# Key norms by a Gram product and by accumulating squares, a rounded context, and one more plain tile pair

## The chip, the cores and the metric

The kernel runs on one core of a Trainium2 chip. The metric is the device time of one execution in microseconds, as the median of several runs. Five engines work side by side, each in its own order: TensorE (PE, with its weight loads as PEld), VectorE (DVE), ScalarE (ACT), GpSimd (POOL), and SyncE (SP), which issues DMAs. They wait for one another through semaphores.

## What is computed

A decoder layer: self attention, cross attention, a feed-forward part, each followed by a layer norm of the sum. The change is in the cross attention, which attends from 16 x 56 tokens to 16 contexts of 1500 rows with 16 heads of 128:

```python
q = rmsnorm((hidden_states @ Wq).reshape(B, Sq, H, D), gq)
k = rmsnorm((encoder_hidden_states @ Wk).reshape(B, Skv, H, D), gk)
v = (encoder_hidden_states @ Wv).reshape(B, Skv, H, D)
scores = jnp.einsum('bqhd,bkhd->bhqk', q, k) / np.sqrt(D)
attn = jax.nn.softmax(scores, axis=-1)
out = jnp.einsum('bhqk,bkhd->bqhd', attn, v)
return out.reshape(B, Sq, H * D) @ Wo
```

Here `rmsnorm` divides by the root of the mean square over the 128 entries of a head and multiplies by a gain.

## The kernel before

The query path folds the key weight into the queries (`wkT`, `q_prime`), so scores are the product of a context row with a folded query, and the keys themselves are needed only for their norms: the score of a key is scaled by `rk`, the inverse root of its mean square. All products of float32 operands are made as three passes with rounded parts (`three`, lines 1417 to 1421): high x high, high x low, low x high.

The cross attention runs in phases, one per batch, through `each_phase`; a phase has 24 steps `j`, twice (halves `h`, eight heads each) over twelve tiles `t` of 125 context rows. Each engine has the same loop over phases and steps, with its work at fixed places of a step, so the order of the work on an engine is the order of the lines of its `body`. Things that belong to an earlier step lag behind by fixed numbers of steps: shifts by 14, exponentials by 15, denominators by 17, low parts of the probabilities by 18, the product with the context (`xa_o_ps`) by 21.

In step `j` of a phase TensorE makes, in this order: the keys of the next batch for four heads into one bank of a ring of three (`project_k(ph, j, 0)`), the scores of tile `t` (`xa_s_ps`, two banks), at t = 9 the denominator of the half before (`closes`, lines 1476 and 1478: the second product needs `den_lo`), at t = 1 and 2 the turn and spread of the maximum, four more heads of keys (`project_k(ph, j, 1)`), and one tile of the product with the context: three passes when the tile is split, one plain float32 product (line 1510, in two parts) for the tiles of a pair that is not (`PAIR_SPLITS`). A bank of keys may be written anew when `squared` says so: the first bank of step j waits for the second one of step j - 2, the second bank of step j for the first one of step j - 1.

ScalarE's step: the rounded context of the next batch (`split_high`, `ctxT_hi`, every fourth step), the square of the first bank into `sq` (line 1226), `gmax` at t = 2, the logarithm and reciprocal of the denominator at t = 9 (lines 1236, 1238; they wait for line 1478), the exponentials of a pair of tiles at odd steps (`probs`, line 1248, and again rounded into `p_hi`, line 1250, if the pair is split), `nat_hi` at steps 17 and 21, then the second bank: two heads squared with the accumulator (line 1266, an activation and a read of the accumulator), two into `sq` (line 1267), and `den_hi` at t = 7.

VectorE's step: the scores times `rk` out of the bank (line 1336), the sums of the squares of the step before (line 1349, six heads), the running maximum (line 1357), the shift of a pair (line 1375), and at t = 9 three corrections of the denominator and the output (lines 1388 to 1394).

GpSimd's step: `den_lo` at t = 8 (waits for `den_hi`), `ctxT_lo` every fourth step (waits for `ctxT_hi`), refinement of `rk`, the shift of a pair's scores at t = 0, the running denominator (line 1170), the low part of the probabilities of a split pair (line 1184), the low part of the context (`nat_r`, line 1190), and `q_lo`.

Of the kernel before, what the change touches and what calls it, by code (L numbers as in the profile page):

```python
# [522 lines left out]
def query_path(nc, outer, a, ident, gains, x1T_hi, x1T_lo, qo, wk_parts, xq_lo, wk_in, ctxT_in, wk_loaded, ctxT_loaded,  # L523
# [5 lines left out]
    with ctx:  # L529
# [117 lines left out]
        def gpsimd(pool):  # L647
# [4 lines left out]
            for v in range(V):  # L652
# [11 lines left out]
                if v in PART_AT:  # L664
# [3 lines left out]
                                       ).then_inc(wq_lo_ready, 1)  # L668

# [67 lines left out]
        path = Arrays()  # L737
        path.sync, path.tensor, path.gpsimd, path.scalar, path.vector = sync, tensor, gpsimd, scalar, vector
# [208 lines left out]
def cross_attention(nc, a, qo, wk_parts, ctxT_in, ctxT_lo, probs, probs_r, wk_in, wk_loaded, ctxT_loaded, vo, vo_loaded,  # L947
# [6 lines left out]
    with ctx:  # L954
# [32 lines left out]
        qmax = sb("xa_qmax", [QW, QC], F32R)  # L987
        k_ps = ctx.enter_context(nc.psum_tensor("xa_k_ps", [P, 3, 512], F32))
# [28 lines left out]
        def squares(ph, j):  # L1017

            if ph.b == -1:
                return scores[0:KP, KT + 4 * (j % 2):KT + 4 * (j % 2) + 3, :, :].rearrange("p s h q -> p (s h q)")[:, 0:UH * XD]  # L1020
            return sq[:, j % 2, :]
# [7 lines left out]
        k_done, squared, summed = sem("xa_k_done"), sem("xa_squared"), sem("xa_summed")  # L1029
# [22 lines left out]
        def _(sp):  # L1052
# [13 lines left out]

            def body(ph):
                if ph.within(0, 13):
                    for c in range(4):
                        load_part(ph, c)  # L1070
# [20 lines left out]
                if ph.b == -1:  # L1091
                    mlp.store_parts(sp)
# [824 lines left out]
```

## Time and profile before

| | us |
|---|---|
| median of 3 runs | 1323.13 |
| lowest and highest run | 1322.19, 1323.25 |
| span of the profiled execution | 1321.1 |
| cross attention, keys only (before the first scores) | 153 to 187 |
| phase 0 | 187 to 243 |
| fourteen like phases, about 66.45 each | 243 to 1173 |
| scores without keys, output and feed-forward part | 1173 to 1321 |

The median lies 2.0 us above the profiled span. In a timeline a line has the start in us from the span's beginning, the duration, engine, line, operation, out<-in with names, the shape, a count, and in brackets how long the engine stood idle before it and what ended that. An engine starts the next instruction before the last has ended, so what an instruction costs in a row of them is the distance of the starts, not its duration. TensorE's ends are modelled; its starts are used. The granted clock is 1.00 (2.4 GHz) in all the stretches used.

### The profile page before, as it was taken

What the parts mean: (1) busy time and instruction counts of PE and PEld (TensorE: products, weight loads), DVE (VectorE), ACT (ScalarE), POOL (GpSimd) and SP (SyncE); (2) the same over time, 40 slices, a digit from 0 to 9 for tenths busy, and PEclk for the clock granted to TensorE, in tenths of its full rate; (3) what the DMA queues carried; (4) which work ended last, traced back from release to release, by engine and by line L of the source; (5) the groups of instructions that cost most, each with busy time, mean ns of one, the idle gap of its engine ahead of it and who ended that gap; (6) DMA issues with size and microseconds to landing.
All of it is one profiled execution on the core that took longest, in us unless ns stands there. A gap on an engine that the chain in (4) does not pass through costs nothing.

```text
span 1321.1 us, 21768 instructions
## 1 busy us (share of the span) xinstructions
PE 1290.7 (98%) x6516; PEld 1059.3 (80%) x6516; DVE 1155.3 (87%) x1777; ACT 1074.3 (81%) x3171; POOL 1089.0 (82%) x922
## 2 busy tenths in 40 slices
PE   8989999999999999999999999999999999999998
PEld 5767677788888888888888888888888888878787
DVE  5866689999999999999999999999999999997755
ACT  2667788899999999999999999999899999973442
POOL 5644452989999999999999999999999999999840
PEclk9989999999999999999999999999999999999999
DMA  7140230101010101010101010101010101030300
GB/s 254 46 160 1 80 136 13 36 13 36 13 36 12 36 12 36 13 36 13 36 13 36 13 36 13 35 13 36 13 36 10 38 9 40 1 112 1 115 24 29
DMA packets 27845, 54.12 MB, mean 41 GB/s; under 512 B 2816, under 2 KB 22400, under 8 KB 25936
## 3 DMA queue, kind: packets, MB, share of 16 engines
q1 hardware_dynamic: 26736, 52.38, 11.8%
q8 instruction: 52, 0.85, 0.3%
q14 instruction: 65, 0.53, 0.1%
q10 hardware_dynamic: 992, 0.36, 0.1%
HBM read 44.60 MB, written 8.13 MB: 40 GB/s over the span
## 4 chain that ended last, share of the span: by engine, by line
PE 83%; ACT 5%; DVE 5%; POOL 4%; issue 3%; ACTq 0%; POOLq 0%; DVEq 0%
PE xa_k_ps L1419 12%; PE xa_k_ps L1420 11%; PE xa_k_ps L1421 11%; PE xa_s_ps L1420 5%; PE xa_s_ps L1421 5%; PE xa_s_ps L1419 5%; PE xa_o_ps L1419 5%; PE xa_o_ps L1421 4%; PE xa_o_ps L1420 4%; PE om_ps L1516 3%; PE xa_o_ps L1510 3%; PE xq_ps L634 2%; POOL xa_den L1170 1%; POOL probs_r L1184 1%; DVE xa_ss L1349 1%
## 5 line engine op out<-in xcount | busy, mean ns | idle before, releaser
L1349 DVE TENSOR_REDUCE xa_ss<-xa_sq 125x6 f32<-125x768 f32 x360 | 339.5, 943 | 3.7 <-ACT xa_sq L1267 2.2
L1184 POOL TENSOR_TENSOR probs_r<-probs,xa_p_hi 125x896 fp32r<-125x896 f32 (+1 forms) x160 | 330.4, 2065 | 5.3
L1419 PE MATMUL xa_k_ps<-wk_parts,xa_ctxT_hi 128*125 128x512 f32 x768 | 324.0, 422 | 6.2 <-ACT xa_sq L1267 5.9
L1420 PE MATMUL xa_k_ps<-wk_parts,xa_ctxT_hi 128*125 128x512 f32 x768 | 302.8, 394 | 0.0
L1421 PE MATMUL xa_k_ps<-wk_parts,ctxT_lo 128*125 128x512 f32 x768 | 302.4, 394 | 0.0
L1336 DVE TENSOR_TENSOR xa_scores<-xa_s_ps,xa_rk 125x448 f32<-125x448 f32 x384 | 237.8, 619 | 50.8 <-PE xa_s_ps L1421 48.4
L1170 POOL TENSOR_TENSOR xa_den<-probs,xa_den 125x896 f32<-125x896 f32 x128 | 272.8, 2131 | 3.7 <-ACT probs L1248 3.7
L1226 ACT ACTIVATE xa_sq<-xa_k_ps 125x512 f32<-125x512 f32 x360 | 213.8, 594 | 26.0 <-DVE xa_ss L1349 16.6
L1248 ACT ACTIVATE probs<-xa_scores 125x896 f32<-125x896 f32 x192 | 182.8, 952 | 57.0 <-POOL xa_scores L1159 35.1
L1266 ACT ACTIVATE xa_k_ps<-xa_k_ps 125x128 f32<-125x128 f32 x720 | 193.9, 270 | 21.6 <-PE xa_k_ps L1421 21.3
L1357 DVE TENSOR_TENSOR xa_max_ps<-xa_scores,xa_max_ps 125x448 f32<-125x448 f32 x320 | 198.1, 619 | 0.6
L1375 DVE TENSOR_TENSOR xa_scores<-xa_scores,xa_o_ps 125x896 f32<-125x896 f32 x161 | 173.6, 1081 | 2.5 <-ACT xa_gmax L1231 2.5
L1419 PEld LDWEIGHTS xa_k_ps<-wk_parts,xa_ctxT_hi 128*125 128x125 f32 x768 | 142.3, 185 | 41.2 <-ACT xa_sq L1267 21.3
L1421 PEld LDWEIGHTS xa_k_ps<-wk_parts,ctxT_lo 128*125 128x125 f32 x768 | 142.1, 185 | 35.6
L1420 PEld LDWEIGHTS xa_k_ps<-wk_parts,xa_ctxT_hi 128*125 128x125 f32 x768 | 143.3, 187 | 20.8 <-issue 6.0
L1419 PE MATMUL xa_s_ps<-xa_q_hi,xa_ctxT_hi 128*125 128x448 f32 x384 | 143.9, 375 | 0.0
L1250 ACT ACTIVATE xa_p_hi<-xa_scores 125x896 fp32r<-125x896 f32 x150 | 141.3, 942 | 0.0
L1421 PE MATMUL xa_s_ps<-xa_q_hi,ctxT_lo 128*125 128x448 f32 x384 | 140.3, 365 | 0.0
L1420 PE MATMUL xa_s_ps<-xa_q_lo,xa_ctxT_hi 128*125 128x448 f32 x384 | 140.3, 365 | 0.0
L1266 ACT ACTIVATION_READ_ACCUMULATOR xa_k_ps<-xa_k_ps 125x1 f32 x720 | 136.8, 190 | 0.0
L1267 ACT ACTIVATE xa_sq<-xa_k_ps 125x256 f32<-125x256 f32 x360 | 134.1, 373 | 0.0
L1419 PE MATMUL xa_o_ps<-xa_p_hi,xa_nat_hi 125*128 125x448 f32 x310 | 116.8, 377 | 1.2 <-POOL probs_r L1184 1.1
(187 smaller groups left out, 2479.1 us busy)
## 6 DMA issues: line engine op xcount, KB each, us to landing
xa_ctx_nat<-in_ctx SPq DMA_DIRECT2D x16, 750.0 KB
ctxT_in<-in_ctxT SPq DMA_DIRECT2D x84, 125.0 KB, 2.1
qo<-in_xo_w SPq DMA_DIRECT2D x1, 2048.0 KB, 16.7
qo<-in_xq_w SPq DMA_DIRECT2D x1, 2048.0 KB, 15.3
vo_scratch<-qo SPq DMA_DIRECT2D x2, 1024.0 KB, 4.0
w_parts_scratch<-ws_hi SPq DMA_DIRECT2D x2, 1024.0 KB, 4.1
w_parts_scratch<-ws_lo SPq DMA_DIRECT2D x2, 1024.0 KB, 5.3
vo<-vo_scratch SPq DMA_DIRECT2D x1, 2048.0 KB, 8.8
```

The costliest lines, as they stand in the source:

```text
L1170: pool.tensor_tensor(den2[:, :, :], probs_pair(y), so_far, ALU.add).then_inc(den_done, 1)
L1184: pool.tensor_tensor(probs_r[0:KP, slots, :], probs[0:KP, slots, :], p_hi[:, y // 2 % (NPR // 2), first:2, :].bitcast(F32), ALU.subtract). ...
L1226: act.activation(squares(ph, j)[:, 0:4 * XD], k_ps[0:KP, (2 * j) % 3, :], ACT.Square).then_inc(squared, 1)
L1248: act.activation(probs_pair(y), score_pair(ph, y), ACT.Exp).then_inc(exp_done, 2)
L1266: act.activation(cols, cols, ACT.Square, accum_out=ss[:, j // 2, head:head + 1])
L1336: dve.tensor_tensor(scores[0:KP, ph.at(STEPS, j) % SC, :, :], raw, key_scale, ALU.mult).then_inc(s_taken, 1)
L1349: dve.tensor_reduce(ss[:, i // 2, UH * (i % 2):UH * (i % 2) + vector_heads(of)], squares(of, i).rearrange("p (g d) -> p g d", d=XD), AX.X, ...
L1357: dve.tensor_tensor(cmax[0:KP, :] if t == KT - 1 else max_ps[0:KP, 0:UW], score_slot(ph, j), max_ps[0:KP, 0:UW], ALU.max).then_inc(max_don ...
L1375: dve.tensor_tensor(score_pair(ph, y), score_pair(ph, y), spread_pair(y), ALU.subtract).then_inc(vector_shifted, 1)
L1419: pe.matmul(out, l_hi, r_hi, start=first, stop=False)
L1420: pe.matmul(out, l_hi, r_lo, start=False, stop=False)
L1421: return pe.matmul(out, l_lo, r_hi, start=False, stop=last)
```

## The change

Of the eight heads of a half, three (`GH`) get their norm in another way. The weight of such a head is replaced by its Gram matrix G = Wk Wk', which TensorE makes once in the query path (`gram`). The bank then holds Gc in place of the key, and VectorE sums c'Gc with `tensor_tensor_reduce` (`formed`). The low part of c is put into the other factor: the context is loaded a second time by rows (`ctx_m`), ScalarE rounds half of it (`round_m`), GpSimd subtracts that (`take_half`), and so c - c_hi/2 with a factor of two gives the two mixed terms. The third pass of the first bank is then needed for one head only, 128 columns of 512. The other five heads are squared on ScalarE with its accumulator, one of the first bank and four of the second, both after the exponentials of the step; `sq` and the sums on VectorE go. The tiles 2 and 3 of a half are no longer split (`PAIR_SPLITS`), so their `p_hi`, `probs_r`, `nat_hi` and `nat_r` go and their product is a plain one.

```diff
+        GRAM_AT, GRAM_BANKS, GRAM_HEADS = (V, V + 1), (0, 3), (0, UH)
+            def gram(i):
+                pe.wait_ge(qn_ready, V - 3 if i == 0 else V)
+                for g in range(QH):
+                    head = wkT[:, GRAM_HEADS[i] + g, :]
+                    mm = pe.matmul(ps[:, GRAM_BANKS[i], g * C:(g + 1) * C], head, head, start=True, stop=True)
+                mm.then_inc(gram_mm, 1)
...
-WH = 6
+GH = 3
+MT = 4
+M_HI_AT = {3: (0, 2), 11: (1, 0), 19: (1, 1)}
+M_AT = {6: (0, 2), 14: (1, 0), 22: (1, 1)}
-PAIR_SPLITS = (0, 2, 2, 2, 2, 2)
+PAIR_SPLITS = (0, 0, 2, 2, 2, 2)
-LAST_SPLITS = (0, 1, 1, 1, 1, 1)
+LAST_SPLITS = (0, 0, 1, 1, 1, 1)
-NAT_PARTS = slice(2, 4), slice(4, 6), slice(6, 12)
+NAT_PARTS = slice(4, 6), slice(6, 8), slice(8, 12)
...
 SP
+            def load_m(ph, part):
+                wait(sp, formed, ph.at(STEPS, 2 * MT * (part + 1)) if ph.b >= 0 else 0)
+                src = a.ctx[ph.b + 1].rearrange("(p t) c -> p t c", t=KT)
+                sp.dma_start(m_tiles(part), src[:, MT * part:MT * (part + 1), :]).then_inc(m_loaded[part], 16)
...
 GpSimd
+            def take_half(ph, part):
+                pool.wait_ge(m_hi_ready, m_count(ph, part))
+                pool.tensor_tensor(m_tiles(part), m_tiles(part), m_hi[:, :, :].bitcast(F32), ALU.subtract
+                                   ).then_inc(m_ready, 1)
                     if split_at(ph, j):
                         ahead, c = split_at(ph, j)
                         split_low(ph.shift(ahead), c)
+                    if m_part(M_AT, ph, j):
+                        take_half(*m_part(M_AT, ph, j))
-                    if y is not None and y % KT:
+                    if y is not None and split_tiles(ph, y):
...
 ScalarE
+            def round_m(ph, part):
+                act.wait_ge(m_loaded[part], 16 * (ph.b + 2))
+                wait(act, m_ready, m_count(ph, part) - 1)
+                act.activation(m_hi[:, :, :], m_tiles(part), ACT.Copy, scale=0.5).then_inc(m_hi_ready, 1)
-                    if ph.within(-1, 14):
-                        wait(act, k_done, ph.at(2 * STEPS, 2 * STEPS + 2 * j + 1))
-                        wait(act, summed, ph.at(STEPS, STEPS + j - 1))
-                        act.activation(squares(ph, j)[:, 0:4 * XD], k_ps[0:KP, (2 * j) % 3, :], ACT.Square
-                                       ).then_inc(squared, 1)
+                    if m_part(M_HI_AT, ph, j):
+                        round_m(*m_part(M_HI_AT, ph, j))
...
-                        own = vector_heads(ph) - 4
-                        act.wait_ge(k_done, ph.at(2 * STEPS, 2 * STEPS + 2 * j + 2))
-                        for g in range(own, 4):
-                            head = UH * (j % 2) + 4 + g
-                            cols = k_ps[0:KP, (2 * j + 1) % 3, g * XD:(g + 1) * XD]
-                            act.activation(cols, cols, ACT.Square, accum_out=ss[:, j // 2, head:head + 1])
-                        act.activation(squares(ph, j)[:, 4 * XD:(4 + own) * XD],
-                                       k_ps[0:KP, (2 * j + 1) % 3, 0:own * XD], ACT.Square).then_inc(squared, 1)
+                        for c, heads in ((0, range(GH, 4)), (1, range(4, UH))):
+                            if c == 0:
+                                act.wait_ge(formed, ph.at(STEPS, STEPS + j + 1))
+                            else:
+                                act.wait_ge(k_done, ph.at(2 * STEPS, 2 * STEPS + 2 * j + 2))
+                            for g in heads:
+                                head = UH * (j % 2) + g
+                                cols = k_ps[0:KP, (2 * j + c) % 3, (g - 4 * c) * XD:(g - 4 * c + 1) * XD]
+                                last = act.activation(cols, cols, ACT.Square, scale=MEAN ** 0.5,
+                                                      accum_out=ss[:, j // 2, head:head + 1])
+                            last.then_inc(squared, 1)
...
 VectorE
+                    if ph.within(-1, 14):
+                        if j % (2 * MT) == 0:
+                            dve.wait_ge(m_ready, m_count(ph, j // (2 * MT)))
+                        dve.wait_ge(k_done, ph.at(2 * STEPS, 2 * STEPS + 2 * j + 1))
+                        for g in range(GH):
+                            cols = k_ps[0:KP, (2 * j) % 3, g * C:(g + 1) * C]
+                            head = UH * (j % 2) + g
+                            form = dve.tensor_tensor_reduce(cols, cols, ctx_m[:, j // 2, :], 2 * MEAN, 0.0, ALU.mult, ALU.add,
+                                                            ss[:, j // 2, head:head + 1])
+                        form.then_inc(formed, 1)
                     if ph.within(0, 15):
                         wait(dve, s_done, pos_s(ph, j) + 1)
...
-                        dve.wait_ge(squared, ph.at(2 * STEPS, 2 * STEPS + 2 * j))
-                        dve.tensor_reduce(ss[:, i // 2, UH * (i % 2):UH * (i % 2) + vector_heads(of)],
-                                          squares(of, i).rearrange("p (g d) -> p g d", d=XD), AX.X, ALU.add
-                                          ).then_inc(summed, 1)
...
 TensorE, project_k
-                return three(k_ps[0:KP, (2 * j + c) % 3, :], ctxT_hi[:, i, t, :], ctxT_lo[:, i, t, :],
-                             wk_hi[:, cols], wk_lo[:, cols])
+                out = k_ps[0:KP, (2 * j + c) % 3, :]
+                if c == 0:
+                    own = slice(cols.start + GH * C, cols.stop)
+                    pe.matmul(out, ctxT_hi[:, i, t, :], wk_hi[:, cols], start=True, stop=False)
+                    pe.matmul(out, ctxT_hi[:, i, t, :], wk_lo[:, cols], start=False, stop=False)
+                    return pe.matmul(out[:, GH * C:], ctxT_lo[:, i, t, :], wk_hi[:, own], start=False, stop=True)
+                return three(out, ctxT_hi[:, i, t, :], ctxT_lo[:, i, t, :], wk_hi[:, cols], wk_lo[:, cols])
```

The storing of the feed-forward weights' parts on SP is interleaved with the first loads of `ctx_m`, and where the first phase's weight parts are made, the Gram columns are copied out of their banks and the others as before.

## Rows read from the trace of the kernel before

**Rows 1.** Busy us of each engine by stretch (from:to, length; counts in brackets).
```profile
153.00:187.00 34.00, 33.89 (x145) 26.49 (x145) 27.62 (x26) 30.00 (x58) 21.82 (x28) 1.00 0.54 209
...
243.00:309.40 66.40, 66.11 (x306) 55.10 (x305) 62.38 (x93) 60.70 (x190) 62.43 (x46) 1.00 0.08 24
1173.00:1206.00 33.00, 30.87 (x144) 25.74 (x144) 25.32 (x39) 15.38 (x26) 32.48 (x22) 1.00 0.25 89
```
The columns behind the length are PE, PEld, DVE, ACT, POOL, then the granted clock, the DMA share and GB/s.

**Rows 2.** Timeline of PE: the denominator's second product, and around step 22.
```profile
667.51 0.36 PE L1478 MATMUL xa_s_ps<-xa_den_lo,xa_ones_r 125*128 125x448 f32 x1
...
700.52 0.37 PE L1478 MATMUL xa_s_ps<-xa_den_lo,xa_ones_r 125*128 125x448 f32 x1
...
701.43 0.92 PE L1510 MATMUL xa_o_ps<-probs,xa_ctx_nat 125*128 125x448 f32 x2
...
702.41 0.39 PE L1420 MATMUL xa_k_ps<-wk_parts,xa_ctxT_hi 128*125 128x512 f32 x1
702.64 0.39 PE L1421 MATMUL xa_k_ps<-wk_parts,ctxT_lo 128*125 128x512 f32 x1
...
703.48 0.40 PE L1419 MATMUL xa_k_ps<-wk_parts,xa_ctxT_hi 128*125 128x512 f32 x1
...
705.38 0.49 PE L1419 MATMUL xa_k_ps<-wk_parts,xa_ctxT_hi 128*125 128x512 f32 x1 [0.29 <-ACT xa_sq L1267]
...
734.05 0.36 PE L1478 MATMUL xa_s_ps<-xa_den_lo,xa_ones_r 125*128 125x448 f32 x1
```

**Rows 3.** Timeline of ACT from step 9 to step 12.
```profile
667.91 0.54 ACT L1236 ACTIVATE xa_rden<-xa_s_ps 128x448 f32<-128x448 f32 x1 [0.42 <-PE xa_s_ps L1478]
...
670.66 0.26 ACT L1266 ACTIVATE xa_k_ps<-xa_k_ps 125x128 f32<-125x128 f32 x1
...
670.94 0.25 ACT L1266 ACTIVATE xa_k_ps<-xa_k_ps 125x128 f32<-125x128 f32 x1
...
673.48 0.60 ACT L1226 ACTIVATE xa_sq<-xa_k_ps 125x512 f32<-125x512 f32 x1 [0.58 <-DVE xa_ss L1349]
673.98 0.95 ACT L1248 ACTIVATE probs<-xa_scores 125x896 f32<-125x896 f32 x1
...
675.66 0.27 ACT L1266 ACTIVATE xa_k_ps<-xa_k_ps 125x128 f32<-125x128 f32 x1
...
676.49 0.41 ACT L1214 ACTIVATE xa_ctxT_hi<-ctxT_in 128x250 fp32r<-128x250 f32 x1
```

**Rows 4.** Timeline of POOL: the ends of a stretch without a gap.
```profile
676.98 0.73 POOL L1113 TENSOR_TENSOR ctxT_lo<-ctxT_in,xa_ctxT_hi 128x250 fp32r<-128x250 f32 x1 [1.24 <-ACT xa_ctxT_hi L1214]
...
698.33 1.16 POOL L1146 TENSOR_TENSOR xa_den_lo<-xa_den,xa_den_hi 125x448 fp32r<-125x448 f32 x1
```

**Rows 5.** Timeline of PE around four short matmuls in a row.
```profile
714.68 0.36 PE L1420 MATMUL xa_s_ps<-xa_q_lo,xa_ctxT_hi 128*125 128x448 f32 x1
714.88 0.37 PE L1421 MATMUL xa_s_ps<-xa_q_hi,ctxT_lo 128*125 128x448 f32 x1
715.09 0.54 PE L1444 MATMUL xa_o_ps<-xa_ident,xa_qmax 112*125 112x112 f32 x4
...
715.76 0.40 PE L1420 MATMUL xa_k_ps<-wk_parts,xa_ctxT_hi 128*125 128x512 f32 x1
```

**Rows 6.** Timeline of DVE in step 9.
```profile
667.14 1.08 DVE L1375 TENSOR_TENSOR xa_scores<-xa_scores,xa_o_ps 125x896 f32<-125x896 f32 x1
668.14 0.62 DVE L1336 TENSOR_TENSOR xa_scores<-xa_s_ps,xa_rk 125x448 f32<-125x448 f32 x1
668.67 0.94 DVE L1349 TENSOR_REDUCE xa_ss<-xa_sq 125x6 f32<-125x768 f32 x1
669.53 0.62 DVE L1357 TENSOR_TENSOR xa_max_ps<-xa_scores,xa_max_ps 125x448 f32<-125x448 f32 x1
```

**Rows 7.** Groups of POOL by line and shape: count, busy us, mean ns, idle before.
```profile
L1184 POOL TENSOR_TENSOR probs_r<-probs,xa_p_hi 125x896 fp32r<-125x896 f32 x150 | 319.0, 2127 | 4.4
...
L1190 POOL TENSOR_TENSOR xa_nat_r<-xa_ctx_nat,xa_nat_hi 125x768 fp32r<-125x768 f32 x15 | 27.8, 1856 | 0.0
```

More of the change, by code:

```diff
@@ L930, in early_products, with m_part @@
     return [divmod(i, XH) for i in range(first, last)]
-def vector_heads(ph):
-    return UH if ph.b == -1 else WH
+def m_part(at, ph, j):
+    if j not in at:
+        return None
+    ahead, part = at[j]
+    to = ph.shift(ahead)
+    return (to, part) if to.within(0, B - 2) else None
 def split_at(ph, j):
@@ L1015, in probs_pair, with m_tiles, m_count @@
             return probs[0:KP, y % NPR:y % NPR + 2, :]
[L1017 to L1021, printed above, removed]
+        def m_tiles(part):
+            return ctx_m[:, MT * part:MT * (part + 1), :]
+        def m_count(ph, part):
+            return KT // MT * (ph.b + 1) + part + 1
         wk_hi_ready, wk_lo_ready, ones_set = (
@@ L1028, in cross_attention @@
         qhi_ready, qlo_ready = sem("xa_qhi_ready"), sem("xa_qlo_ready")
-        k_done, squared, summed = sem("xa_k_done"), sem("xa_squared"), sem("xa_summed")
+        k_done, squared, formed = sem("xa_k_done"), sem("xa_squared"), sem("xa_formed")
+        m_loaded = [sem(f"xa_m_loaded{i}") for i in range(KT // MT)]
+        m_hi_ready, m_ready = sem("xa_m_hi_ready"), sem("xa_m_ready")
         mean_ready, ln_ready, table_ready, rk_ready = (
@@ L1078, in body @@
                         load_part(ph, c)
+                    load_m(ph.shift(1), 2)
+                if ph.b == -1:
+                    for part in range(KT // MT):
+                        load_m(Phase(0), part)
+                        if part < 2:
+                            mlp.store_parts(sp, part)
                 if ph.b == B - 1:
@@ L1081, in body @@
                     sp.dma_start(vo[:, :, :], a.vo).then_inc(vo_loaded, 16)
-                    sp.wait_ge(summed, STEPS * B)
+                    sp.wait_ge(formed, STEPS * B)
                     mlp.load_x1(sp)
@@ L1088, in body @@
                     sp.wait_ge(exp_done, STEPS * (B - 1) + 18)
-                    sp.wait_ge(p_hi_ready, SPLIT_PAIRS * (2 * B - 1) + 2)
+                    sp.wait_ge(p_hi_ready, pairs_split(Phase(B - 1), KT + 4))
                     mlp.load_w2(sp)
-                if ph.b == -1:
-                    mlp.store_parts(sp)
             attention.sync(sp)
             query.sync(sp)
+            for part in range(KT // MT):
+                load_m(Phase(-1), part)
             sp.dma_start(ident_in, a.ident).then_inc(ident_loaded, 16)
@@ L1291, in beside @@
             def beside(c):
+                if c in (-6, -4, -2):
+                    round_m(Phase(-1), (c + 6) // 2)
                 if 0 <= c < 4:
-                    if c == 0:
+                    part = slice(c * 512, (c + 1) * 512)
+                    if c % 2 == 0:
+                        made, own = slice(part.start, part.start + GH * C), slice(part.start + GH * C, part.stop)
+                        act.wait_ge(query.gram_mm, c // 2 + 1)
+                        act.activation(wk_hi[:, made], query.gram_ps(c // 2)[:, 0:GH * C], ACT.Copy)
                         act.wait_ge(wk_loaded, 16)
-                    part = slice(c * 512, (c + 1) * 512)
-                    act.activation(wk_hi[:, part], wk_in[:, part], ACT.Copy).then_inc(wk_hi_ready, 1)
+                        act.activation(wk_hi[:, own], wk_in[:, own], ACT.Copy).then_inc(wk_hi_ready, 1)
+                    else:
+                        act.wait_ge(wk_loaded, 16)
+                        act.activation(wk_hi[:, part], wk_in[:, part], ACT.Copy).then_inc(wk_hi_ready, 1)
                 if c == 4:
@@ L1403, in beside @@
                     dve.wait_ge(wk_hi_ready, c)
+                    if c % 2:
+                        made, own = slice(part.start, part.start + GH * C), slice(part.start + GH * C, part.stop)
+                        dve.tensor_tensor(wk_lo[:, made], query.gram_ps((c - 1) // 2)[:, 0:GH * C],
+                                          wk_hi[:, made].bitcast(F32), ALU.subtract)
+                        part = own
                     dve.tensor_tensor(wk_lo[:, part], wk_in[:, part], wk_hi[:, part].bitcast(F32), ALU.subtract
```

65 lines of the change are left out of this document (39 added, 26 removed).

## The prediction

> **What bounds the kernel now.** I read four views, from coarse to fine. First the busy times by stretch [rows 1]: one whole phase of the cross attention (243.0 to 309.4 us, 66.4 us long, granted clock 1.00, which is the 2.4 GHz level) keeps TensorE busy 66.1 us, but VectorE 62.4, ScalarE 60.7 and GpSimd 62.4 us as well. Fourteen phases look like this one, so the kernel is bound by TensorE with three engines 4 to 6 us behind it: the question is less what TensorE saves than whether the others' order lets it.
>
> Second, TensorE's timeline [rows 2]. The denominator's second product (L1478), which needs GpSimd's `den_lo`, is a mark that occurs once per half phase: 667.51, 700.52, 734.05. The halves last 33.0 and 33.5 us. Inside them matmuls start back to back (a 512-column pass every 0.23 us: 702.41 to 702.64), and the one stall is before 705.38, where a bank waits for ScalarE's squares.
>
> Third, ScalarE's and GpSimd's timelines between two marks [rows 3, 4]; here lies what decides. After the mark at 667.51 ScalarE does logarithm, reciprocal, two exponentials, squares of steps 9, 10, 11, and then `ctxT_hi` (676.49, 9.0 us after the mark). GpSimd stands waiting for just that (1.24 us) and starts `ctxT_lo` at 676.98. From there it has no gap until `den_lo` ends at 698.33 + 1.16 = 699.49, which is 1.03 us before the next mark. So the half from step 9 to step 21 holds a chain: mark, 9.47 us of ScalarE, 22.51 us of GpSimd, 1.03 us of slack, mark. TensorE is ahead of it by 1.03 us only.
>
> **What the change saves.** *TensorE.* Per step the third pass of the first bank shrinks from 512 to 128 columns. The nearest row is the group of four 112-column matmuls [rows 5]: from the pass ahead (714.88) to the second pass behind (715.76) 0.88 us, less the distances of those two long ones (0.20 for 448 columns, 714.68 to 714.88, and 0.23), is 0.11 each. So 0.23 - 0.11 = 0.12 us per step, 24 steps: 2.9 us a phase. The four tile passes that become plain cost more: a plain one takes 702.41 - 701.43 - 0.23 = 0.75 us [rows 2] against three passes of 0.20 to 0.21 = 0.61 [rows 2, 5], so 4 x 0.14 = 0.56 us back. Net 2.3 us a phase.
> The Trainium skill (TensorE: Matmul & The Clock Gate, Part 1, Wait — 56ns, not 53.3ns?) states 55.6 ns start to start for 128 columns at the fast clock; by it the saving would be 4.1 us in place of 2.9. The row's matmuls, each with its own weight load, are at twice that, and the row decides.
>
> *GpSimd* loses two `probs_r` subtractions of 2.13 us per phase [rows 7] and 256 of the 768 columns of one `nat_r` (0.56 us), and gains three subtractions of 125x512. Those lie between 1.16 us (448) and 1.86 us (768) [rows 4, 7]: 1.30, or 1.25 start to start. Net -1.0 us a phase, but not evenly: see below.
>
> *ScalarE* loses per step one square of 512 (0.50), the 256-wide one and two heads (0.83 together, 675.66 to 676.49), and gains three more heads with accumulator: five at 0.28 each (670.66 to 670.94, the read included) = 1.40 [rows 3]. That is +0.07 a step, +1.7 a phase; two `p_hi` exponentials of 0.84 (half of 673.98 to 675.66) go (-1.7), the shorter `nat_hi` gives 0.2, three roundings of 512 (about 0.5 each, as the 512 square) cost 1.5. About +1.3: 62 us.
>
> *VectorE* loses 24 reductions at 0.86 us start to start (668.67 to 669.53) [rows 6] = 20.6 us, and gains 72 multiply-and-sums of 128, which no row shows. Low end: the line through 0.53 (448) and 1.00 (896) gives 0.20 for 128. High end: a second small instruction for the sum, which pays the line's fixed 0.06 and loses the 0.09 by which VectorE's instructions overlap now: 0.35. I take 0.27, nearer to how ScalarE's read of 0.09 adds to its head: 72 x 0.27 = 19.4, so about 61 us; ends 56 and 67.
>
> **What it moves, and where that bites.** Two moves matter.
> (a) The first bank (`k_ps`, c = 0) was freed by a square at the head of ScalarE's step. Now VectorE forms first, and ScalarE's one head of that bank comes after the step's exponentials, directly before the second bank. TensorE's second bank of the next step waits for it. At steps 9 and 21 ScalarE cannot start its logarithm before the mark; the squares begin 670.66 - 667.51 = 3.15 us after it (plus 0.5 of `nat_hi` at step 21), the head is done 0.4 later, and TensorE, which would go on at 703.48 - 700.52 = 2.96 less 0.12, waits until 4.1: a new stall of 1.2 us at step 22. From there to the first bank of step 23 is 0.70 + 0.75, so that starts 5.5 us after the mark where it was 4.86: 0.7 lost. The other 11 short passes of that half give 1.3, two plain tiles take 0.28. Half from step 21: 33.5 - 0.35 = 33.2 us.
> (b) In the other half ScalarE's segment up to `ctxT_hi` loses 5.83 us of squares and waits (670.66 to 676.49) less the 1.68 of exponentials among them (673.98 to 675.66) = 4.15, and gains 15 heads x 0.28 = 4.2, one rounding (step 11) 0.5, and a wait for VectorE's step 10, whose formation is queued behind the reciprocal's three corrections: about 0.3 (0 to 0.6). That is +0.9. GpSimd's segment gains the subtraction at step 14, 1.25, and loses nothing: both removed `probs_r` (steps 8 and 20) are queued outside it, and what step 8 saves ends in the wait for `ctxT_hi`. So +2.1 us on a chain with 1.03 of slack: the mark at step 21 comes 1.1 us later, 34.1 us after the last one.
> Together a phase takes 34.1 + 33.2 = 67.3 in place of 66.5 us. The 13 phases that prepare a next rounded context: +10 us; the last of the 14 keeps its time.
>
> *The rest, one line each.* First phase, keys only (153 to 187, TensorE 33.9 of 34 busy [rows 1]): ScalarE becomes its bound with 24 x 1.4 + six splits of 0.3 + two roundings = 36.5, and bank c = 1 is released later: +4 (2 to 6). Query part: eight 128-column plain products, three roundings and split copies next to chains that wait on one another: +1 (0 to 3). Phase 0 has scores but only half of the exponentials and no denominator until the next phase, so its short passes may count: -1 (0 to -3). After the keys, GpSimd is the bound for 33 us (32.5 busy [rows 1]) and drops one full and two half subtractions: -2 (0 to -3). The maximum with zero in place of a multiplication costs the same. The context's loads, three of 250 KB per phase on SP, wait for `formed` of steps 7, 15 and 23; what stands behind them in SP's queue waits for later steps anyway, and ScalarE wants the data four steps (10 us) later: nothing. Behind VectorE's new waits for a bank and for `m_ready` stand the scores, which TensorE needs two steps later: nothing. Sum: +2.
> 1321.1 + 10 + 2 = 1333 us of span. The median of the runs is 2.0 above the profiled span, so 1335 us.
>
> **Rivals.**
> 1. *The cover holds (faster).* If ScalarE's segment and GpSimd's subtraction cost no more than the 1.03 us of slack, for instance because VectorE is early and the 512-wide pieces are cheaper than interpolated, TensorE sets the pace. For it: 2.3 us saved per phase, and every engine's sum is at or below 63 us. It decides where (b) stays under 1.0 us. With the stalls of (a), half (b) would lose 0.45 at step 10 and 0.28 in plain tiles against 1.3 saved: -0.6, with the other half -0.9 a phase, 14 phases, plus 2: 1312 us. With no stall at all: -2.3 x 14 + 2, 1293 us.
> 2. *VectorE becomes the bound (slower still).* At 0.35 us per multiply-and-sum VectorE needs 67 us a phase and waits about 1 more: +1.5 x 14 + 2, 1346 us. The Trainium skill (VectorE: DVE Perf Modes, Two Vector instructions with no wait between them) says that an operation which writes out its accumulator is two instructions; no row here shows what the second costs on VectorE. It would make this rival likelier, and is one reason that I do not take the low end.
> 3. *Gain and loss cancel*: half (b) loses 0.4 and half (a) gains 0.4; the start's +2 is all that is left: 1325 us.
> 4. *The short pass saves nothing* (128 columns cost as much as 512): the half from step 21 ends at +1.0 in place of -0.35, 1352 us. Against it stands the 0.11 of [rows 5].
>
> **How the numbers follow.** Forecast 0.48 (own range 1328 to 1343); rival 1 0.28, of it 0.16 near 1312 and 0.12 near 1293; rival 2 0.12; rival 3 0.09; rival 4 0.03. A measurement of this kernel can tell about 0.2% (2.6 us) from no change. Rival 1 is faster: 0.28; rival 3 mostly the same, with a little of the forecast: 0.12; the others slower: 0.60. The range 1303 to 1348 leaves out the fast end of rival 1 and the top of rivals 2 and 4, under 0.2.
>
> **What would show it.** Right: marks 34.1 and 33.2 us apart in turn; GpSimd gapless from `ctxT_lo` of step 12 to `den_lo`, and TensorE waiting for that `den_lo` before the mark; `ctxT_hi` ending 10.3 us after a mark (9.4 now); a wait of some 1.2 us of TensorE for a ScalarE square in step 22; multiply-and-sums 0.2 to 0.35 us apart. Wrong: both halves near 32 us (rival 1), or VectorE without idle time (rival 2). The forecast falls if the short passes free TensorE enough that `den_lo` still comes ahead of the mark.

## The result and the profile after

The changed kernel takes 1339.8 us (median; 1339.6 to 1339.9) where the kernel before takes 1323.2: a ratio of 1.0125, 95% interval 1.0111 to 1.0139. It is slower by 16.6 us. The forecast was 1335 and slower; the time lies 4.8 us above it, inside the range. The profiled execution of the changed kernel has a span of 1337.9 us (before: 1321.1).

By stretch (distances between TensorE's first projections of keys in two phases): start to the first projection 153.4 before, 154.7 after; the keys-only phase 34.1, now 41.3; phase 0 55.5, now 52.8; each of the 13 middle phases 66.46, now 67.43; the last one with projections, up to the first score of the final phase, 66.5 both times (0.1 less now); the scores of the final phase 59.6, now 57.8; the rest +0.3. So +1.3 +7.2 -2.7 +12.6 -0.1 -1.8 +0.3 = +16.8.

Busy time of the changed kernel by stretch, to be read against [rows 1]: the keys-only phase and one middle phase (columns as there: PE, PEld, DVE, ACT, POOL, clock, DMA, GB/s).

```profile
154.70:196.00 41.30, 37.66 (x147) 23.12 (x145) 21.46 (x147) 37.89 (x245) 24.04 (x29) 1.00 0.49 184
645.40:712.80 67.40, 65.12 (x301) 52.22 (x301) 60.37 (x213) 61.92 (x287) 61.79 (x47) 1.00 0.11 36
```

The sums came out as forecast (VectorE 60.4 for 61, ScalarE 61.9 for 62, GpSimd 61.8 for 61.4), no engine is full, and the phase is longer all the same. The marks of [rows 2] show where: the timeline of PE of the changed kernel, with the passes around step 22.

```profile
645.37 0.47 PE L1561 MATMUL xa_s_ps<-xa_den_lo,xa_ones_r 125*128 125x448 f32 x1
...
678.52 0.46 PE L1561 MATMUL xa_s_ps<-xa_den_lo,xa_ones_r 125*128 125x448 f32 x1
...
712.79 0.47 PE L1561 MATMUL xa_s_ps<-xa_den_lo,xa_ones_r 125*128 125x448 f32 x1
...
714.78 0.39 PE L1510 MATMUL xa_k_ps<-wk_parts,xa_ctxT_hi 128*125 128x512 f32 x1
715.01 0.22 PE L1511 MATMUL xa_k_ps<-wk_parts,ctxT_lo 128*125 128x128 f32 x1
715.07 0.41 PE L1497 MATMUL xa_s_ps<-xa_q_hi,xa_ctxT_hi 128*125 128x448 f32 x1
715.32 0.37 PE L1498 MATMUL xa_s_ps<-xa_q_lo,xa_ctxT_hi 128*125 128x448 f32 x1
715.52 0.36 PE L1499 MATMUL xa_s_ps<-xa_q_hi,ctxT_lo 128*125 128x448 f32 x1
716.99 0.50 PE L1497 MATMUL xa_k_ps<-wk_parts,xa_ctxT_hi 128*125 128x512 f32 x1 [1.10 <-ACT xa_k_ps L1327]
```

From the mark of step 21 to that of step 9 (645.37 to 678.52) 33.15 us, from step 9 to step 21 (678.52 to 712.79) 34.27; over all middle phases 33.2 and 34.2 in turn. Before, the two were 33.5 and 33.0. Behind the mark at 712.79 stands the forecast wait of step 22, 1.10 us at 716.99: TensorE may fill the second bank of that step only when ScalarE has squared its head of the first bank of step 21. The long half holds the chain of [rows 3, 4]; here are its links on ScalarE and on GpSimd in the changed kernel:

```profile
688.62 0.40 ACT L1269 ACTIVATE xa_ctxT_hi<-ctxT_in 128x250 fp32r<-128x250 f32 x1
...
691.98 0.96 ACT L1306 ACTIVATE probs<-xa_scores 125x896 f32<-125x896 f32 x1 [1.54 <-issue]
...
710.75 0.57 ACT L1332 ACTIVATE xa_den_hi<-xa_den 125x448 fp32r<-125x448 f32 x1
```

```profile
689.10 0.73 POOL L1155 TENSOR_TENSOR ctxT_lo<-ctxT_in,xa_ctxT_hi 128x250 fp32r<-128x250 f32 x1 [3.55 <-ACT xa_ctxT_hi L1269]
689.78 2.12 POOL L1214 TENSOR_TENSOR xa_scores<-xa_scores,xa_gmax 125x896 f32<-125x896 f32 x1
...
696.03 1.29 POOL L1175 TENSOR_TENSOR xa_ctx_m<-xa_ctx_m,xa_m_hi 125x512 f32<-125x512 f32 x1
...
711.57 1.17 POOL L1199 TENSOR_TENSOR xa_den_lo<-xa_den,xa_den_hi 125x448 fp32r<-125x448 f32 x1
```

`ctxT_hi` ends 689.02 - 678.52 = 10.5 us after the mark (9.4 before), GpSimd waits 3.55 us for it, then has no gap (nothing over 0.1 us) until `den_lo` ends at 712.74, 0.05 us before the mark. So far that is the forecast's picture. One sign of it is weak: TensorE was to wait for `den_lo` at the mark, and there it loses only some 0.2 us (712.35 to 712.79, where 0.20 is usual). More of its time in this half goes in steps 10, 14 and 18, where a bank waits for ScalarE's squares:

```profile
682.20 0.50 PE L1497 MATMUL xa_k_ps<-wk_parts,xa_ctxT_hi 128*125 128x512 f32 x1 [0.58 <-ACT xa_k_ps L1327]
...
694.11 0.50 PE L1497 MATMUL xa_k_ps<-wk_parts,xa_ctxT_hi 128*125 128x512 f32 x1 [0.27 <-ACT xa_k_ps L1327]
...
704.69 0.50 PE L1497 MATMUL xa_k_ps<-wk_parts,xa_ctxT_hi 128*125 128x512 f32 x1 [0.29 <-ACT xa_k_ps L1327]
...
712.35 0.37 PE L1559 MATMUL xa_s_ps<-xa_den_hi,xa_ones_r 125*128 125x448 f32 x1
```

And look at 691.98: ScalarE too stands still, 1.54 us, until 0.08 us after GpSimd's shift of a pair of scores ends (689.78 + 2.12 = 691.90). That shift is queued behind `ctxT_lo`. The row puts the wait down to "issue"; run 2 shows that it is the shift. The same wait was in the trace of before, which names it, and the prediction passed over it. The second row is ScalarE's `den_hi` later in the same half:

```profile
679.87 0.96 ACT L1248 ACTIVATE probs<-xa_scores 125x896 f32<-125x896 f32 x1 [1.09 <-POOL xa_scores L1159]
...
697.67 0.58 ACT L1271 ACTIVATE xa_den_hi<-xa_den 125x448 fp32r<-125x448 f32 x1
```

### The profile page after: what moved, and what is told of

It is laid out like the page before. It is cut to its first block, busy times and chain, and to the rows that moved or that the text cites. A ratio compares the mean times of both kernels' runs of the same rounds, so it can differ in the third digit from the quotient of the medians.

```text
span 1337.9 us, 25024 instructions
## 1 busy us (share of the span) xinstructions
PE 1278.6 (96%) x6470; PEld 1014.8 (76%) x6470; DVE 1116.8 (83%) x3699; ACT 1103.5 (82%) x4821; POOL 1072.8 (80%) x938
## 4 chain that ended last, share of the span: by engine, by line
POOL 35%; PE 23%; issue 17%; DVE 12%; ACT 12%; DMA 1%; POOLq 0%; DVEq 0%; ACTq 0%
POOL xa_den L1225 14%; POOL probs_r L1239 8%; ACT xa_k_ps L1327 6%; DVE xa_k_ps L1400 3%; PE om_ps L1600 3%; POOL xa_scores L1214 3%; POOL xa_nat_r L1245 3%; ACT probs L1306 2%; DVE xa_scores L1415 2%; DVE xa_max_ps L1429 2%; PE xq_ps L636 2%; POOL ctxT_lo L1155 2%; PE xa_o_ps L1593 2%; POOL xa_ctx_m L1175 1%; DVE xa_ss L1400 1%
## 5 line engine op out<-in xcount | busy, mean ns | idle before, releaser
L1327 ACT ACTIVATE xa_k_ps<-xa_k_ps 125x128 f32<-125x128 f32 x1920 | 498.6, 260 | 35.1 <-DVE xa_ss L1400 34.0
L1400 DVE CUSTOM_DVE_ANT_0 xa_k_ps<-xa_k_ps,xa_ctx_m 125x128 f32<-125x128 f32 x1152 | 304.2, 320 | 81.6 <-PE xa_k_ps L1511 81.6
L1327 ACT ACTIVATION_READ_ACCUMULATOR xa_k_ps<-xa_k_ps 125x1 f32 x1920 | 355.7, 185 | 0.0
L1239 POOL TENSOR_TENSOR probs_r<-probs,xa_p_hi 125x896 fp32r<-125x896 f32 (+1 forms) x128 | 264.1, 2063 | 3.2
L1509 PE MATMUL xa_k_ps<-wk_parts,xa_ctxT_hi 128*125 128x512 f32 x384 | 194.6, 507 | 3.6 <-ACT xa_k_ps L1327 3.6
L1497 PE MATMUL xa_k_ps<-wk_parts,xa_ctxT_hi 128*125 128x512 f32 x384 | 165.1, 430 | 33.6 <-ACT xa_k_ps L1327 33.3
L1400 DVE DVE_READ_ACCUMULATOR2_ANT xa_ss<- 125x1 f32 x1152 | 163.8, 142 | 0.1
L1498 PE MATMUL xa_k_ps<-wk_parts,xa_ctxT_hi 128*125 128x512 f32 x384 | 151.8, 395 | 0.0
L1510 PE MATMUL xa_k_ps<-wk_parts,xa_ctxT_hi 128*125 128x512 f32 x384 | 151.4, 394 | 0.0
L1499 PE MATMUL xa_k_ps<-wk_parts,ctxT_lo 128*125 128x512 f32 x384 | 151.2, 394 | 0.0
L1155 POOL TENSOR_TENSOR ctxT_lo<-ctxT_in,xa_ctxT_hi 128x250 fp32r<-128x250 f32 x96 | 70.1, 730 | 94.0 <-ACT xa_ctxT_hi L1269 94.0
L1593 PE MATMUL xa_o_ps<-probs,xa_ctx_nat 125*128 125x448 f32 x272 | 124.6, 539 | 0.0
L1497 PEld LDWEIGHTS xa_k_ps<-wk_parts,xa_ctxT_hi 128*125 128x125 f32 x384 | 71.0, 185 | 66.1 <-ACT xa_k_ps L1327 61.7
```

The costliest lines, as they stand in the source:

```text
L1239: pool.tensor_tensor(probs_r[0:KP, slots, :], probs[0:KP, slots, :], p_hi[:, y // 2 % (NPR // 2), first:2, :].bitcast(F32), ALU.subtract). ...
L1327: last = act.activation(cols, cols, ACT.Square, scale=MEAN ** 0.5, accum_out=ss[:, j // 2, head:head + 1])
L1400: form = dve.tensor_tensor_reduce(cols, cols, ctx_m[:, j // 2, :], 2 * MEAN, 0.0, ALU.mult, ALU.add, ss[:, j // 2, head:head + 1])
L1497: pe.matmul(out, l_hi, r_hi, start=first, stop=False)
L1498: pe.matmul(out, l_hi, r_lo, start=False, stop=False)
L1499: return pe.matmul(out, l_lo, r_hi, start=False, stop=last)
```

## The experiments

Theory at the start: the forecast's chain. Rivals: ScalarE's own order, VectorE's hand-over (ScalarE waiting for VectorE's forms), or the sum of an engine's work. "The long half" is that from step 9 to step 21, "the other half" that from step 21 to step 9. All edits are against the changed kernel unless said.

**1. GpSimd's subtraction out of its stretch.**

```diff
-M_AT = {6: (0, 2), 14: (1, 0), 22: (1, 1)}
+M_AT = {6: (0, 2), 12: (1, 0), 22: (1, 1)}
...
+                    if m_part(M_AT, ph, j):
+                        take_half(*m_part(M_AT, ph, j))
                     if split_at(ph, j):
```

> Against the changed kernel only GpSimd's subtraction of step 14 moves: it runs at step 12, ahead of the split of that step, in the 3.55 us in which GpSimd now waits for ScalarE's ctxT_hi. Nothing is added or left out. Chain theory (the half from the mark of step 9 to that of step 21 is set by ScalarE up to ctxT_hi and by GpSimd from there to den_lo): GpSimd's stretch is 1.25 us shorter, and that half falls from 34.2 to about 33.1 us, where TensorE's own work and its wait for the first bank come next; the other half stays at 33.2; 13 phases, 1339.8 - 13 x 1.1 = 1326 us (1323 to 1330). Rival A, ScalarE's order sets both halves (its logarithm starts only 0.26 us after it could): the half loses 0.3 at most, 1336 us. Rival B, VectorE's hand-over or the sum of an engine's work sets the pace: no change, 1339 to 1341 us.

Measured 1336.9 us, 2.9 less; the expected 1326 is missed. The long half falls from 34.2 to 34.0 only. The timeline of POOL says what comes next: `den_lo` now waits for ScalarE.

```profile
687.46 0.73 POOL L1155 TENSOR_TENSOR ctxT_lo<-ctxT_in,xa_ctxT_hi 128x250 fp32r<-128x250 f32 x1 [2.12 <-ACT xa_ctxT_hi L1269]
...
709.75 1.15 POOL L1199 TENSOR_TENSOR xa_den_lo<-xa_den,xa_den_hi 125x448 fp32r<-125x448 f32 x1 [1.04 <-ACT xa_den_hi L1332]
```

GpSimd is 1.04 us early and has to wait for `den_hi`, which ScalarE reaches no sooner. So two arms start at `ctxT_hi` and end at `den_lo`: GpSimd's own queue, and, some 0.2 us shorter, GpSimd's split and shift, then ScalarE from the exponentials to `den_hi`. Rival A's number is met in this half (0.3 less at most, 1336 us); whether ScalarE's order sets both halves is left to run 2. Of the 1.25 us that the subtraction takes of GpSimd's time, the half gives back 0.2.

**2. GpSimd's shift ahead of the split.** The block of `SHIFT_LAG` moves ahead of the block of `split_at` (and so of the refinement of `rk`, which stands between the two), nothing else.

> Against the changed kernel only GpSimd's one shift per half (its subtraction of the maximum from a pair of scores, 2.1 us) moves ahead of the split at steps 12 and 0; it depends on nothing of that step, and ScalarE's exponentials of that step wait for it (1.54 and 1.34 us now). Chain theory: GpSimd's stretch behind ctxT_hi is 2.1 us shorter, the half from step 9 to 21 falls to about 33.0, where TensorE with its wait for the first bank is next (as in the run with the subtraction moved), and ScalarE reaches den_hi earlier in the other half too, which stays bound by the wait for the first bank, 33.1: 1339.8 - 13 x 1.2 = 1324 us (1318 to 1329). Rival A, ScalarE's order sets both halves: its 1.5 and 1.3 us of waiting go, each half loses about 1.2, 1339.8 - 14 x 2.4 = 1306 us. Rival B (VectorE, or the sum of an engine's work): no change, 1339 to 1341 us.

Measured 1318.5 us, 21.3 less, and below the kernel before (ratio 0.9961, 0.9946 to 0.9975). The long half falls from 34.2 to 32.6, as much as the 1.54 us that ScalarE stood still. ScalarE's exponential starts without a wait, and GpSimd's wait for `ctxT_hi` is filled with the shift:

```profile
680.86 0.94 ACT L1306 ACTIVATE probs<-xa_scores 125x896 f32<-125x896 f32 x1
```

```profile
675.82 2.13 POOL L1206 TENSOR_TENSOR xa_scores<-xa_scores,xa_gmax 125x896 f32<-125x896 f32 x1
679.62 0.72 POOL L1155 TENSOR_TENSOR ctxT_lo<-ctxT_in,xa_ctxT_hi 128x250 fp32r<-128x250 f32 x1 [1.66 <-ACT xa_ctxT_hi L1269]
```

Both arms are cut by this one move, since the shift lies on both. The other half stays at 33.2, although ScalarE's 1.34 us of waiting goes there too, so rival A, that ScalarE's order sets both halves (1306 us), falls. The time lies at the fast edge of the chain theory's range (1318 to 1329), since the long half fell below the 33.0 that it gave. Something else holds the other half: TensorE still waits 1.10 us in step 22 (at 706.11).

**3. The same move in the kernel before.**

> The kernel before, with GpSimd's shift ahead of the split at steps 12 and 0 and nothing else. It tells whether the gain of that move belongs to the change. Theory that TensorE bounds the kernel before, with 0.5 us of waits a phase: no gain, 1323 us (1321 to 1324). Rival, the arms bind there too: faster by 7 us or more, 1316 us.

Measured 1323.2 us, ratio 0.9999 (0.9989 to 1.0008). The kernel before gains nothing from it: that fits the prediction's reading that TensorE is the limit there and the arms have room.

**4. ScalarE's rounding behind `ctxT_hi`.**

```diff
-M_HI_AT = {3: (0, 2), 11: (1, 0), 19: (1, 1)}
+M_HI_AT = {3: (0, 2), 12: (1, 0), 19: (1, 1)}
```

> Against the changed kernel only ScalarE's rounding of step 11 (0.5 us) moves to step 12, behind ctxT_hi; nothing is left out. Theory of two arms (formed after the runs that moved GpSimd's subtraction and its shift): in the half from step 9 to 21 two arms start at the end of ctxT_hi, GpSimd's to den_lo and, 0.2 us shorter, GpSimd's split and shift, then ScalarE from its exponentials to den_hi. The rounding lies ahead of both, and behind ctxT_hi it fills ScalarE's 1.54 us of waiting for the shift: both arms end 0.5 us earlier, that half falls from 34.2 to 33.7, the other stays: 1339.8 - 13 x 0.5 = 1333 us (1332 to 1335). Rival, the way up to ctxT_hi doesn't count (only what comes behind it does): 1340 us.

Measured 1332.3 us, 7.5 less; long half 33.7. The rounding lies ahead of both arms and counts in full (0.54 a phase, 13 x 0.54 = 7.0), the subtraction lies on one arm and counts 0.2.

**5. The first bank's head earlier in ScalarE's step.** The head goes behind the first exponential of the pair, the four heads of the second bank stay.

> Against the changed kernel only ScalarE's order within a step changes: its one head of the first bank comes between the two exponentials of a pair and ahead of the rounded context's split, instead of after them, so that the first bank is freed earlier. The prediction's reading of the half from step 21 to step 9 (33.2 us, of it 1.2 us a new wait of TensorE for the first bank in step 22): the wait goes, that half falls to about 32.2, the other half stays at 34.2, since GpSimd's chain sets it: 1339.8 - 14 x 1.0 = 1326 us. Rival A, that half is set by ScalarE's order up to den_hi (GpSimd waits 0.6 us for it, and den_lo ends 0.1 us before the mark): TensorE's wait only moves from step 22 to the mark or to later banks, 1339 us (1336 to 1342). Rival C, an earlier head makes ScalarE wait for VectorE's forms: slower, up to 1350 us.

Measured 1339.9 us: no change. But the timeline of PE shows that this is no clean test. TensorE's wait left step 22 and came back in step 23, where the first bank waits for the heads that stayed:

```profile
716.06 0.40 PE L1503 MATMUL xa_k_ps<-wk_parts,xa_ctxT_hi 128*125 128x512 f32 x1
...
718.46 0.49 PE L1515 MATMUL xa_k_ps<-wk_parts,xa_ctxT_hi 128*125 128x512 f32 x1 [0.78 <-ACT xa_k_ps L1287]
```

**6. The heads of both banks earlier.** All five come behind the first exponential, ahead of `p_hi` and `nat_hi`.

> The changed kernel with the third of the three moves alone: on ScalarE the heads of both banks come right behind the first exponential, ahead of the rounded context's exponential and of the split of the values. TensorE's waits for the banks in steps 10, 11, 22 and 23 should be gone (they were only moved from step 22 to 23 by the run with one head early). The prediction's reading, that this wait makes the half from step 21 to 9 33.2 us long: that half falls to 32.0, the other stays at 34.2: 1339.8 - 14 x 1.2 = 1323 us. Rival, behind TensorE's wait stands ScalarE's arm in that half too (its 1.34 us of waiting for GpSimd's shift, then den_hi): that half stays at 33.1, and TensorE waits at the mark instead: 1338 us (1336 to 1340).

Measured 1339.3 us, halves 34.2 and 33.15, the lengths that the rival gave. Now the waits of steps 22 and 23 are gone, and the half from step 21 is as long as ever: ScalarE still stands 1.55 us for the shift (at 725.94), TensorE loses its time behind that stall instead (0.40 us of it for a bank at 730.40), and `den_lo` waits 0.65 us for `den_hi` and ends 0.05 us before the mark. In the long half, too, TensorE's waits of steps 10 and 11 are gone; it stands 0.73 us for `den_lo` at the mark instead, as the forecast had it, and the half stays.

```profile
712.87 0.47 PE L1562 MATMUL xa_s_ps<-xa_den_lo,xa_ones_r 125*128 125x448 f32 x1 [0.73 <-POOL xa_den_lo L1199]
...
730.40 0.49 PE L1498 MATMUL xa_k_ps<-wk_parts,xa_ctxT_hi 128*125 128x512 f32 x1 [0.40 <-ACT xa_k_ps L1316]
```

```profile
744.83 1.15 POOL L1199 TENSOR_TENSOR xa_den_lo<-xa_den,xa_den_hi 125x448 fp32r<-125x448 f32 x1 [0.65 <-ACT xa_den_hi L1333]
```

So the half from step 21 has two limits within 0.1 us: TensorE's wait for the bank (run 2 leaves it alone) and ScalarE's wait for the shift (this run leaves it alone). Taking one of them away shows next to nothing; run 7 takes away both.

**7. All three moves together** (subtraction and shift ahead of the split, heads of both banks first).

> The changed kernel with three moves and nothing left out: GpSimd's subtraction at step 12 ahead of the split, GpSimd's shift ahead of the split, and on ScalarE the heads of both banks right behind the first exponential, ahead of the rounded context's exponential and of the split of the values. Theory: with both arms cut, TensorE is the limit in both halves, and its waits for the first and second bank in steps 10, 11, 22 and 23 (0.85 and 1.4 us) mostly go, since after a mark only the logarithm, the reciprocal and one exponential stand ahead of the heads: halves of 32.1 and 32.4 us, 64.5 a phase in place of 67.4, 1339.8 - 14 x 2.8 = 1301 us (1298 to 1310). Rival, ScalarE's 62 us of work a phase with its waits is the limit behind the arms: 65.5 or more, 1314 to 1318 us, no better than with the shift alone.

Measured 1294.4 us, ratio to the kernel before 0.9781 (0.9767 to 0.9796): faster than both. The halves are 32.1 and 32.0; the time lies 4 us below the expected range, since the other half came to 32.0 for 32.4. TensorE is busy 63.90 of 64.10 us of a phase, where it was 65.12 of 67.40.

```profile
657.90:722.00 64.10, 63.90 (x301) 52.25 (x300) 60.15 (x213) 61.72 (x288) 61.95 (x47) 1.00 0.12 37
```

VectorE's hand-over was not tried alone in these phases. ScalarE waits for VectorE's forms on the second arm, 0.84 us at 700.93 in the changed kernel, and that wait is still 0.84 us in this run, at 678.72, in a half of 32.1. So it does not hold the half at 34.2; what it costs is not shown.

**8. What the short pass is worth**, once in the changed kernel and once in that of run 7:

```diff
-                if c == 0:
-                    own = slice(cols.start + GH * C, cols.stop)
...
                 return three(out, ctxT_hi[:, i, t, :], ctxT_lo[:, i, t, :], wk_hi[:, cols], wk_lo[:, cols])
```

> Against the changed kernel the first bank's third pass has 512 columns again, as before the change; it adds the low part of the context times the three Gram matrices, which the changed kernel leaves out, and nothing else. It costs TensorE what the short pass saves: 24 x 0.12 = 2.9 us a phase. Chain theory: the half from step 9 to 21 has its pace from ScalarE and GpSimd, and TensorE's 1.4 us are taken from its waits: 34.2 as now, at most 34.4; the other half, where TensorE is next to the limit, goes from 33.2 to 34.2 or less: 1339.8 + 14 x 1.0 = 1354 us at most, 1340 at least (if ScalarE sets that half too). Rival, TensorE's sum sets the pace after all: + 15 x 2.9, 1383 us. Rival, the short pass saved nothing: 1340 us and the same distances between TensorE's passes (0.23 us) in both kernels.

> The changed kernel with all three moves (1294 us) and the first bank's third pass at 512 columns again, which adds the low part of the context times the Gram matrices. With the arms cut, TensorE is the limit in both halves, and the short pass should be worth what its distances say, 24 x 0.12 = 2.9 us a phase less the 0.4 us that TensorE still waits: 14 x 2.6 and 1.5 in the first phases, 1294.4 + 38 = 1332 us (1329 to 1337). Rival, another engine is the limit (GpSimd, 61.9 us of work and without a gap in one half): 1310 us or less.

In the changed kernel: 1358.0 us, 18.3 more, above the expected 1354 at most. The long half does not feel it (34.0, even 0.2 less, for which no run gives the reason), the other takes 34.5 for 33.2, and the keys-only phase and phase 0, which the expectation left out, 1.6 us more each. In run 7's order: 1330.1 us, 35.7 more, both halves 33.2. So TensorE's saving was real, 66.47 - 64.15 = 2.3 us a phase, and the changed kernel kept half of it: in the long half all of it went into waiting.

**9. The plain pair alone, in the kernel before.** `PAIR_SPLITS` with its tables as in the changed kernel, nothing else.

> The kernel before with the one more tile pair as plain sums, and without the rest of the change. It gives TensorE four plain tiles a phase for three passes each, by the prediction 4 x 0.14 = 0.56 us more, takes 1.7 us from ScalarE and 2.1 to 2.7 us from GpSimd. Theory that TensorE bounds the kernel before: + 14 x 0.56, 1323.5 + 8 = 1331 us (1328 to 1333). Rival, the kernel before is bound by ScalarE and GpSimd already, with TensorE waiting for them: faster, 1318 us or less. Rival, the extra work falls into TensorE's waits (0.5 us a phase): 1324 us.

Measured 1325.8 us (ratio 1.0019, 1.0009 to 1.0028), 2.5 more, where 8 were expected (1328 to 1333). A middle phase takes 66.8 for 66.46, so 0.35 of the 0.56 us counted, and the final phase's scores get 1.8 us shorter. The price was right (in this trace too a plain tile takes 0.75 us for the 0.61 of three passes); the rest went into waits that TensorE had before, as the second rival said of all of it. TensorE bounds that kernel, but not to the last 0.2 us.

**10. The keys-only phase: VectorE's hand-over.** Two runs. In the first, ScalarE does one head of the second bank ahead of the first bank's head in that phase; in the second the forms there read 16 of the 128 columns, which leaves the rest out of the first batch's norms.

> The changed kernel with one move in the first phase (keys only) alone: ScalarE does one head of the second bank ahead of the head of the first bank, then the other three. Nothing is left out. That phase takes 41.3 us where 38 were forecast. Theory of the hand-over: a step is as long as the way from a freed bank over TensorE's three passes and VectorE's three forms to ScalarE's first-bank head, 1.75 us, where ScalarE has only 1.4 us of work; with one head moved ahead of that wait, a step takes about 1.55: 4 to 5 us less, 1335 us. Rival, ScalarE's own work (24 x 1.4 and the rest) is the length of the phase: no change, 1340 us. Rival, loads or GpSimd's splits set it: no change.

> The changed kernel, except that in the first phase (keys only) VectorE's multiply-and-sums take 16 of each head's 128 columns, so that the norms of the first batch's six heads leave out the rest; everything else is as in the changed kernel. That phase takes 41.3 us, of which ScalarE is busy 37.9. Hand-over theory (a step waits for TensorE's pass, VectorE's three forms and ScalarE's head in turn): the forms fall from 0.75 to 0.4 or 0.5 us a step, and ScalarE's waits of 3.4 us shrink or go: 38 to 39.5 us, 1337 us (1336 to 1338.5). Rival, ScalarE's own order and TensorE's passes set the phase, whatever VectorE does: 41.3 us, 1339.8.

First run: 1339.8 us, the phase 41.9 for 41.3. ScalarE's waits in that phase did not go, they changed: seven of 0.22 to 0.45 us for VectorE became fourteen of 0.20 us for TensorE. A hand-over in a ring of three banks has another side, which the expectation left out. Second run: 1337.4 us, the phase 39.1:

```profile
154.50:193.50 39.00, 35.89 (x146) 23.26 (x145) 13.28 (x147) 37.50 (x246) 24.04 (x29) 1.00 0.52 195
```

```profile
172.50 0.22 DVE L1401 CUSTOM_DVE_ANT_0 xa_k_ps<-xa_k_ps,xa_ctx_m 125x16 f32<-125x16 f32 x1
...
172.59 0.26 DVE L1401 CUSTOM_DVE_ANT_0 xa_k_ps<-xa_k_ps,xa_ctx_m 125x16 f32<-125x16 f32 x1
```

Of the phase's extra 7.2 us 2.2 hang on the length of VectorE's forms. With these short ScalarE is busy 37.50 of 39.00, where TensorE was with 33.89 of 34.00 [rows 1]; that the other 5.0 us are ScalarE's own work is read from that, no run takes it away.

## Why the prediction was right, and where not

*The bound of the kernel before* (TensorE, with 1 us of room in the chain) holds in the main: run 3 gains nothing, run 9 costs, though less than its price.

*TensorE's saving* was sized well: the short pass takes 0.06 us to the next start (715.01 to 715.07), the pass behind it 0.25 where 0.20 is usual (715.07 to 715.32, 715.32 to 715.52), together the 0.11 of the forecast; run 8 gives 2.3 us a phase with what else still waits. So rival 4 falls. The Trainium skill (TensorE: Matmul & The Clock Gate, Part 1, Wait — 56ns, not 53.3ns?) states 55.6 ns, and the trace agrees for the pass itself, 0.06; by it alone the gain would be 4.2 us a phase (24 x 0.17; the prediction wrote 4.1), too large by the 0.05 that the next pass pays in each step.

*VectorE's form* (one multiply-and-sum) costs 0.21 to 0.25 us from start to start in these rows (forecast 0.27, 0.20 to 0.35), and rival 2 falls: VectorE is busy 60.4 us of a phase.

```profile
716.39 0.29 DVE L1400 CUSTOM_DVE_ANT_0 xa_k_ps<-xa_k_ps,xa_ctx_m 125x128 f32<-125x128 f32 x1
...
716.60 0.33 DVE L1400 CUSTOM_DVE_ANT_0 xa_k_ps<-xa_k_ps,xa_ctx_m 125x128 f32<-125x128 f32 x1
716.85 0.14 DVE L1400 DVE_READ_ACCUMULATOR2_ANT xa_ss<- 125x1 f32 x1
716.85 0.33 DVE L1400 CUSTOM_DVE_ANT_0 xa_k_ps<-xa_k_ps,xa_ctx_m 125x128 f32<-125x128 f32 x1
...
717.10 0.62 DVE L1415 TENSOR_TENSOR xa_scores<-xa_s_ps,xa_rk 125x448 f32<-125x448 f32 x1
```

The Trainium skill (VectorE: DVE Perf Modes, Two Vector instructions with no wait between them) says that an operation which writes out its accumulator is two instructions. The trace agrees; the second, 0.14 us, starts together with the next form. What it adds to the 0.25 us is not shown; with 16 columns (run 10, second run) the forms come 0.10 us apart, the second instruction included.

*Step (b), the half from step 9*: the length is right (34.1 forecast, 34.2 measured), ScalarE's +0.9 up to `ctxT_hi` is right in size (+1.1), run 4 shows the rounding's 0.5, and GpSimd's stretch from `ctxT_lo` to the end of `den_lo` grew by 1.1 (22.51 to 23.64) for 1.25. What failed is the reading that this stretch alone decides, and with it the price of "the subtraction at step 14, 1.25": moved away it gives back 0.2 (run 1), because the second arm, over the shift and ScalarE to `den_hi`, is only 0.2 us shorter. That arm was there before: `den_hi` ended at 698.25, 0.08 us before GpSimd came to `den_lo` [rows 4]. The change made it longer by 2.0 us, 1.1 up to the exponential (12.4 to 13.5 us after the mark) and 0.9 from there to the end of `den_hi` (18.4 to 19.3), while GpSimd's grew by 2.2. The prediction followed GpSimd's queue to `den_lo` and did not follow who else waits for what is queued behind `ctxT_lo`. With the subtraction out of the way the half is still 34.0. So the right number does not prove the right reason: that the arm which the prediction left out comes to the same time is luck.

*Step (a), the half from step 21*: the wait in step 22 is there, 1.10 us for 1.2, and the half is 33.2 as forecast. But the wait does not set the half by itself (run 6); ScalarE's wait for the shift ties with it.

*The ends* were mis-sized: +2 forecast, +4.3 measured (1.3 + 7.2 - 2.7 - 1.8 + 0.3). The keys-only phase is the term: +4 (2 to 6) forecast, +7.2 measured. Of the 36.5 us reckoned for ScalarE 37.9 are busy, and the hand-over from VectorE to ScalarE, for which the sum had nothing there, adds more: 2.2 us hang on the forms (run 10). Phase 0 gave 2.7 in place of 1, the final phase 1.8 for 2. The middle phases cost 12.6 for 10: 0.97 each for 0.8.

*Rival 1* (the cover holds, 1293 us "with no stall at all") was no fancy: three moves that leave out no work reach 1294. It failed here by the order of the work on GpSimd and ScalarE, not by the size of the saving.

## What to carry to other kernels

When a step waits for another engine's piece, follow everything that is queued behind that piece, not only the engine's own way to the next mark: here one 2.1 us operation, queued behind a split that it does not need, held two engines. If two paths of a loop end within 0.2 us of each other, an experiment that shortens one of them shows next to nothing; shorten both before you call a cause refuted. A saving on the engine that is the limit is worth only what the other engines' order lets through: here the same pass was worth 18 us in one order and 36 in the other.

## What the hardware showed beyond that

A short matmul in a row of long ones did not cost its own time alone: 0.06 us for 128 columns, and 0.05 more in the 448-column pass behind it, in nearly every step. And VectorE's multiply-and-sum with an accumulator, whose records last 0.33 and 0.14 us, comes 0.21 to 0.25 us after the one before: three of them occupy it for 0.71 us (716.39 to 717.10). With 16 columns in place of 128 they come 0.10 us apart.
